# Gate weights two steps later, a gate product ahead of the statistics, and the output's mean taken off before the root

## The chip, the cores and the metric

The kernel runs on the 8 cores of one Trainium2 chip. Every core does the same work on its own two of the sixteen batches; nothing is exchanged between cores. The metric is the device time of one execution on the slowest core, in microseconds (us), as the median of several runs. Five engines work side by side on a core: TensorE (PE in the profile), VectorE (DVE), ScalarE (ACT), GpSimd (POOL) and SyncE (SP, which here only issues transfers). Each runs its own list of instructions in order, and they wait for one another through semaphores.

## The reference

One transformer block over `x` of 16 batches, 512 tokens, 128 channels, with 16 heads of 64 channels and 16 small experts:

```python
q = rmsnorm(q, q_rms_w)                       # per head, over 64 channels
k = rmsnorm(k, k_rms_w)
u_n = u / norm(u)
gate = softplus(einsum('bthd,hd->bht', k, u_n) / sqrt(D))
bias = -dist * omega_eff * gate               # an alibi whose slope depends on the key
attn = softmax(causal(q @ k.T / sqrt(D) + bias))
...
h = silu(x @ gate_w.T) * (x @ up_w.T)         # 16 experts of width 64, and a shared one of 128
routed = sum over experts of combine * (h @ down_w.T)
...
x = x + layernorm(attention(layernorm(x)))
x = x + layernorm(experts(layernorm(x)))
```

## The kernel before

A core treats its two batches one behind the other, in four stages whose instructions are written out by hand for each engine: a prologue (layer norm, transposes and the first projections of batch 0), `iteration(0)` and `iteration(1)` (attention of one batch, eight pairs of heads, with the experts of the batch before and the projections of the next in between), and a tail (projection, norm and experts of the last batch). There is no scheduler: the order on an engine is the order of the calls in the code.

**Prologue.** The projections of queries and keys for a first group of eight heads are eight pieces `qk0` 0 to 7, each of three matrix products (L935 to L937) into one of four PSUM banks in a ring, `ps_work0` to `ps_work3`. ACT squares each piece (L761) and copies it (L751), DVE sums the squares per head (L1408). After four pieces the sums are scaled (L1347) and ACT takes a logarithm (L673) and an exponential (L675), which with three small steps on DVE (`root_fixed`, L1359 to L1362) is the reciprocal root of the keys' mean square. `scale_pair` (L1421) multiplies the keys with it. PE then transposes the scaled pair (L942, piece `tk`), ACT and DVE split the result in two parts (L714, L1401), and the same is done for the queries (L1394 is the last step) ahead of the first score products (L961).

The gate needs `k @ u_n` per head. The kernel folds `Wk` and `u_n` into one 128x16 matrix `wg`: PE does it in two groups of four small products (`gate_weights`, L921, into a bank of its own), DVE copies the result out (L1342) and PE multiplies the tokens with it (piece `gl`, L1062, which waits for `wg`). The alibi slopes need a 256 KB table of key positions that SP loads (L517); POOL makes the first query pattern of it (L574). SP's list is: tokens, three weight chunks, the constants and `WkT`, then three more weight chunks (k, q, v of the second group of heads), the position rows, the expert weights.

**Tail.** The experts of the last batch run in two halves of 256 tokens. For each of nine blocks PE makes gate and up products, ACT the silu, DVE the product of the two (`late_times_up`, L1774). PE broadcasts a token's weight for each expert over 128 rows (`late_broadcast`, L1188) into banks of a ring, DVE multiplies (`late_weigh`, L1782). A bank that a product still has to be read from is not free: the fifth broadcast of the second half takes the bank of the last gate product. Then PE adds up the nine blocks for each of four tiles of 128 tokens (`late_down_tile`, L1198). The output is normalised in three parts, of tiles 0 and 1, of tile 2 and of tile 3: statistics (L1722, L1725) on DVE, `(variance + eps) ** -0.5` on POOL (L625, L628), subtract and scale (L1732) and the addition of the residual (L1801) on DVE, then a transfer by SP. Between the weighings stand the statistics `lno` of the *first* batch's output (L1276, L1279), which POOL (L560, L563, L636, L638), ACT (L871) and POOL again (L640) turn into its output; POOL's list has the roots of the three parts behind L640.

Of the kernel before, what the change touches and what calls it, by code (L numbers as in the profile page):

```python
# [15 lines left out]
P = 128  # L16
# [102 lines left out]
def build(nc, x, Wq, Wk, Wv, WkT, Wproj, k_rms_w, omega, u, router_wT, e_bias, gate_up_T, down_T,  # L119
# [29 lines left out]
    with ExitStack() as ctx:  # L149
# [273 lines left out]
        late_weighed = sem("late_weighed")  # L423
        late_down = sem("late_down")
        late_ready = sem("late_ready")

        def late_nth(name):

# [77 lines left out]
        def _(sp):  # L506
# [7 lines left out]
            for k, g in W_CHUNKS[3:]:  # L514
                src = {"q": Wq, "k": Wk, "v": Wv}[k]
                sp.dma_start(w_raw[:, w_cols(k, g)], src[:, g * BANK:(g + 1) * BANK]).then_inc(w_loaded[k, g], 16)
            sp.dma_start(rows_f[:, :], alibi_rows_in.partition_broadcast(P)).then_inc(rows_in, 16)  # L517
            for dst, c in zip(gu_raw, GU_PIECES):
                sp.dma_start(dst, gate_up_T[:, c]).then_inc(gu_in, 16)
            sp.dma_start(tri_f, tri_in.rearrange("p (e k) -> p e k", k=E)).then_inc(experts_in, 16)  # L520
# [387 lines left out]
        def _(pe):  # L908
# [194 lines left out]
            def prologue():  # L1103

                for kind, i in PROLOGUE:
                    piece(-1, kind, i)
                    if (kind, i) == ("xT", 0):
                        turn_u()
                    if (kind, i) in (("qk0", 3), ("qk0", 4)):
                        gate_weights(i - 3)  # L1110

            def iteration(t):

# [149 lines left out]
        def _(dve):  # L1263
# [371 lines left out]
            def prologue():  # L1635

                unit_u()
                for kind, i in PROLOGUE:
                    if (kind, i) == ("gl", 0):
                        gate_logits(-1, 1)  # L1640
                    else:
                        piece(-1, kind, i)
                    if (kind, i) == ("xT", 0):
                        split_w("q", 0)
                        query_scale()
                        u_columns()
                    if (kind, i) == ("qk0", 1):
                        omega_slopes()
                    if (kind, i) == ("qk0", 4):
                        gate_weights()  # L1650
                        root_fixed(-1, 1, 0, 0)
                        scale_pair(-1, 1, 0, 0)
                    if (kind, i) == ("tk", 0):
                        root_fixed(-1, 1, 0, 1)
                        scale_pair(-1, 1, 0, 1)
                        alibi_columns(-1, 1, 0)
                scale_pair(-1, 1, 1, 1)
                scale_pair(-1, 1, 1, 0)
# [131 lines left out]
                dve.wait_ge(late_down, k + 1)  # L1790
                late_statistics(f"lno_{k}", late_down_tiles(k))

            def late_output_norm(k):

                late_apply(f"lno_{k}", [attn_last[:, n, :] for n in OUT_PARTS[k]], late_down_tiles(k))

            def late_output(k):

                rows_ = slice(OUT_PARTS[k].start, OUT_PARTS[k].stop)
                dve.wait_ge(late_out, late_nth(f"lno_{k}"))  # L1800
                dve.tensor_tensor(out_last[:, rows_, :], attn_last[:, rows_, :], x1_last[:, rows_, :],  # L1801
                                  ALU.add).then_inc(late_ready, 1)

            def tail():

# [24 lines left out]
                    late_times_up(1, i)  # L1830
                for i in range(NB - 1):
                    late_weigh(0, i)
                dve.wait_ge(down_ready, nth(B - 1, -1, 1, 0))
                ln_statistics("lno", tiles(EARLIER_BANK), B - 1, -1)
                for i in range(LATE_WEIGH, NB):
                    late_times_up(1, i)
                for i in range(NB - 1):
                    late_weigh(1, i)
                late_output_stats(0)
                late_output_norm(0)  # L1840
                late_output_stats(1)
                late_output(0)
                for k in range(1, len(OUT_PARTS)):
                    if k > 1:
                        late_output_stats(k)
                    late_output_norm(k)
                    late_output(k)

            prologue()
# [70 lines left out]
```

## Time and profile before

| | us |
|---|---|
| median of 3 runs | 247.74 (247.69 to 248.82) |
| the profiled execution | 248.14 |
| its span on the slowest core (4) | 246.4 |
| its spans on the other cores | 243.1 to 245.9 |
| PE busy | 226.5 (92%) |
| DVE busy | 175.7 (71%) |
| ACT busy | 144.2 (59%) |
| POOL busy | 59.2 (24%) |

The span is the time from a core's first to its last instruction in one profiled execution. Busy times are shares of that span, added up over stages that have different limits: PE is the busiest engine of the whole, but at both ends of the span it waits for others. The granted clock is the share of full speed at which TensorE was allowed to run; 1.00 is 2.4 GHz and 0.50 is 1.2 GHz.

### The profile page before, as it was taken

How to read it: one execution, taken by the hardware profiler on the slowest of the kernel's cores; microseconds unless marked ns; L12 is line 12 of the kernel's file. 1: busy time of each engine (PE TensorE's matmuls, PEld its weight loads, DVE VectorE, ACT ScalarE, POOL GpSimd, SP SyncE). 2: the span in 40 equal slices, each digit the busy share in tenths (PEclk: the TensorE clock that was granted, in tenths of full speed). 3: DMA queues.
4: the chain of work that ended last, by engine and by line, in shares of the span. 5: the costliest groups of instructions: out<-in, count | busy, mean ns of one | idle time of the engine just before them, and what ended most of it. 6: DMA issues, size and time to landing. Idle time of an engine off the chain costs nothing.

```text
span 246.4 us, 6675 instructions; the slowest of 8 cores (243.1 to 246.4 us)
## 1 busy us (share of the span) xinstructions
PE 226.5 (92%) x2675; PEld 188.9 (77%) x2675; DVE 175.7 (71%) x491; ACT 144.2 (59%) x312; POOL 59.2 (24%) x114
## 2 busy tenths in 40 slices
PE   0697899999899999899999999999999989999891
PEld 0485678877778778688898778786877979997791
DVE  2559788859777758977618984988597576687743
ACT  2578788777697978668727768555554032433200
POOL 3251592222040320221302350403022023000232
PEclk9999999999999999999999999999999999999798
DMA  4899101000000000000000000000000000000011
GB/s 122 154 305 264 61 1 45 3 0 4 3 0 4 4 0 3 3 0 3 3 0 3 4 0 4 0 5 0 3 0 4 3 0 0 3 0 3 1 43 43
DMA packets 5230, 6.76 MB, mean 27 GB/s; under 512 B 880, under 2 KB 3312, under 8 KB 5200
## 3 DMA queue, kind: packets, MB, share of 16 engines
q1 hardware_dynamic: 4992, 6.32, 9.7%
q8 instruction: 21, 0.34, 0.6%
q14 instruction: 9, 0.07, 0.1%
q10 hardware_dynamic: 208, 0.02, 0.1%
HBM read 5.82 MB, written 0.52 MB: 26 GB/s over the span
## 4 chain that ended last, share of the span: by engine, by line
PE 68%; DVE 17%; ACT 6%; issue 4%; POOL 2%; DMA 1%; POOLq 0%; DVEq 0%; ACTq 0%
PE ps_work L992 14%; PE ps_scores L961 13%; PE ps_work L935 6%; PE ps_work L942 5%; PE ps_work L937 5%; PE ps_work L936 5%; PE ps_work L1133 3%; PE ps_scores L969 3%; PE ps_work L1073 3%; PE ps_work L1198 2%; PE ps_work L1000 2%; PE ps_scores L1142 2%; DMA xin<-in_x 1%; ACT probs L699 1%; ACT sq L761 1%
## 5 line engine op out<-in xcount | busy, mean ns | idle before, releaser
L587 POOL TENSOR_SCALAR_AFFINE_SELECT probs<-probs 128x384 f32<-128x384 f32 x64 | 31.3, 521 | 103.3 <-ACT probs L699 103.3
L699 ACT ACTIVATE probs<-ps_scores 128x384 f32<-128x384 f32 (+1 forms) x96 | 43.5, 533 | 17.5 <-PE ps_scores L969 17.5
L992 PE MATMUL ps_work<-v,probs 128*64 128x66 f32 x1280 | 40.9, 223 | 0.4 <-DVE th L1586 0.4
L992 PEld LDWEIGHTS ps_work<-v,probs 128*64 128x64 f32 x1280 | 38.7, 138 | 3.2 <-issue 2.5
L1408 DVE TENSOR_REDUCE ssq<-sq 128x8 f32<-128x512 f32 x32 | 21.4, 681 | 11.4 <-ACT sq L761 11.0
L961 PE MATMUL ps_scores<-q_lo,k_hi 64*128 64x256 f32 (+2 forms) x128 | 28.4, 440 | 0.1
L1421 DVE TENSOR_TENSOR qk<-qk,rms 128x512 f32<-128x512 f32 x32 | 23.4, 770 | 0.1
L935 PE MATMUL ps_work<-w_lo,xT_hi 128*128 128x512 f32 x48 | 21.8, 454 | 1.1 <-ACT xT_hi L794 0.9
L761 ACT ACTIVATE sq<-ps_work 128x512 f32<-128x512 f32 x32 | 19.7, 614 | 4.7 <-PE ps_work L937 3.0
L961 PE MATMUL ps_scores<-q_hi,k_lo 64*128 64x256 f32 (+2 forms) x128 | 20.8, 320 | 0.0
L961 PE MATMUL ps_scores<-q_hi,k_hi 64*128 64x256 f32 (+2 forms) x128 | 20.8, 320 | 0.0
L969 PE MATMUL ps_scores<-alibi_queries,alibi_keys 64*128 64x512 bf16 (+3 forms) x128 | 19.9, 307 | 0.0
L937 PE MATMUL ps_work<-w_hi,xT_hi 128*128 128x512 f32 x48 | 19.9, 415 | 0.0
L936 PE MATMUL ps_work<-w_hi,xT_lo 128*128 128x512 f32 x48 | 19.9, 414 | 0.0
L751 ACT ACTIVATE qk<-ps_work 128x512 f32<-128x512 f32 x32 | 19.9, 621 | 0.0
L942 PE MATMUL ps_work<-consts,qk 128*128 128x128 f32 x128 | 17.6, 279 | 1.6 <-DVE qk L1421 1.6
L961 PEld LDWEIGHTS ps_scores<-q_lo,k_hi 64*128 64x128 f32 x128 | 12.4, 190 | 7.9 <-issue 7.0
L709 ACT ACTIVATE q_hi<-ps_work,wqk 128x512 fp32r<-128x512 f32 x16 | 11.0, 690 | 12.4 <-PE ps_work L942 12.4
L1394 DVE SCALAR_TENSOR_TENSOR q_lo<-ps_work,wqk,q_hi 128x512 fp32r<-128x512 f32 x16 | 12.0, 748 | 8.1 <-ACT q_hi L709 8.1
L942 PEld LDWEIGHTS ps_work<-consts,qk 128*128 128x128 f32 x128 | 13.9, 141 | 3.2 <-issue 2.2
L1388 DVE TENSOR_TENSOR y_pair<-ps_work,rsum 128x256 f32<-128x256 f32 x32 | 13.6, 424 | 2.1
L1383 DVE RECIPROCAL rsum<-ps_work 128x4 f32<-128x4 f32 x32 | 5.7, 177 | 10.0 <-PE ps_work L992 9.8
(212 smaller groups left out, 468.4 us busy)
## 6 DMA issues: line engine op xcount, KB each, us to landing
hT<-in_gate_up_T SPq DMA_DIRECT2D x3, 256.0 KB, 7.5
dn<-in_down_T SPq DMA_DIRECT2D x1, 576.0 KB, 8.3
xin<-in_x SPq DMA_DIRECT2D x2, 256.0 KB, 3.6
hT<-in_Wk SPq DMA_DIRECT2D x2, 256.0 KB, 6.4
hT<-in_Wq SPq DMA_DIRECT2D x2, 256.0 KB, 7.0
hT<-in_Wv SPq DMA_DIRECT2D x2, 256.0 KB, 7.5
probs<-in_WkT SPq DMA_DIRECT2D x1, 512.0 KB, 7.3
wp<-in_Wproj SPq DMA_DIRECT2D x1, 512.0 KB, 8.7
```

The source lines that it names most:

```text
L587: last = pool.affine_select(out=v, in_=v, compare_op=ALU.is_ge, fill=0.0, base=0, pattern=[[0, len(cols)], [1, P]], channel_multiplier=-1)
L699: act.activation(pr[2 * (m % 2) + b][:, c0:c0 + n], ps_s[(3 * m + k) % 2][b][:, skipped:skipped + n], ACT.Exp).then_inc(exp_ready, 1)
L761: act.activation(sq[i % 2][:, :], bank(t, kind, i)[:, :], ACT.Square).then_inc(sq_ready, 1)
L935: pe.matmul(dst, lhs_hi, rhs_lo, start=True, stop=False)
L936: pe.matmul(dst, lhs_lo, rhs_hi, start=False, stop=False)
L937: return pe.matmul(dst, lhs_hi, rhs_hi, start=False, stop=True)
L942: last = pe.transpose(dst[:, n * P:(n + 1) * P], tok[:, n, 2 * m:2 * m + 2, :].rearrange("p h d -> p (h d)"), ident[:, :])
L961: pe.matmul(ps_s[n_unit % 2][b][:, c:c + n], lhs[half_of(b), keys], rhs[half_of(b), queries], start=lhs is kh and rhs is ql, stop=False)
L969: last.append(pe.matmul(ps_s[n_unit % 2][b][:, c + n - WIDTH[j]:c + n], alT[m // 4][half_of(b), keys], alQ[half_of(b), m % 4, T - WIDTH[j] ...
L992: last = pe.matmul(y[rows_, i * P:i * P + VW], pr[h % 4][:, at:at + P // 2], vg[g][:, j, c:c + VW], start=(j == 0), stop=(j == i))
L1408: dve.tensor_reduce(ssq[:, 1 - is_k(i), tile_of(i), :], sq[i % 2][:, :].rearrange("p (h d) -> p h d", d=D), AX_X, ALU.add).then_inc(ssq_re ...
L1421: dve.tensor_tensor(tokens, tokens, rms[:, g, :, 1 - is_q, in_group].unsqueeze(3).to_broadcast([P, NT, 2, D]), ALU.mult).then_inc(q_scaled ...
```

## The change

Five edits in three places.

- Prologue, PE and DVE: the two groups of `gate_weights` are issued behind `qk0` pieces 5 and 6 (before: 3 and 4). DVE's copy of `wg` moves from behind the square sum of piece 4 to behind that of piece 6; `root_fixed` stays behind piece 4 and `scale_pair` moves behind piece 5.
- Prologue, SP: the transfer of the position rows is issued behind the second chunk of `Wk`, ahead of the second chunks of `Wq` and `Wv` (before: behind all three).
- Tail, DVE: the last gate product (`late_times_up(1, 8)`) is issued ahead of the statistics `lno` (before: behind them).
- Tail, DVE: `late_output_norm` goes. A new `late_centred` subtracts the mean as soon as it is there, without waiting for POOL's root; `late_output` then scales and adds the residual in one instruction per tile. The three parts run one behind the other (before: the statistics of part 1 stood ahead of the addition of part 0).
- A new semaphore orders the last two.

```diff
@@ SP, loads
             for k, g in W_CHUNKS[3:]:
                 src = {"q": Wq, "k": Wk, "v": Wv}[k]
                 sp.dma_start(w_raw[:, w_cols(k, g)], src[:, g * BANK:(g + 1) * BANK]).then_inc(w_loaded[k, g], 16)
-            sp.dma_start(rows_f[:, :], alibi_rows_in.partition_broadcast(P)).then_inc(rows_in, 16)
+                if (k, g) == ("k", 1):
+                    sp.dma_start(rows_f[:, :], alibi_rows_in.partition_broadcast(P)).then_inc(rows_in, 16)
@@ PE, prologue
-                    if (kind, i) in (("qk0", 3), ("qk0", 4)):
-                        gate_weights(i - 3)
+                    if (kind, i) in (("qk0", 5), ("qk0", 6)):
+                        gate_weights(i - 5)
@@ DVE, prologue
                     if (kind, i) == ("qk0", 4):
+                        root_fixed(-1, 1, 0, 0)
+                    if (kind, i) == ("qk0", 5):
+                        scale_pair(-1, 1, 0, 0)
+                    if (kind, i) == ("qk0", 6):
                         gate_weights()
-                        root_fixed(-1, 1, 0, 0)
-                        scale_pair(-1, 1, 0, 0)
@@ DVE, output
-            def late_output_norm(k):
-
-                late_apply(f"lno_{k}", [attn_last[:, n, :] for n in OUT_PARTS[k]], late_down_tiles(k))
+            def late_centred(k):
+
+                dve.wait_ge(late_aggr, late_tiles(f"lno_{k}"))
+                for i, n in enumerate(OUT_PARTS[k]):
+                    last = dve.tensor_scalar(attn_last[:, n, :], late_down_tiles(k)[i], late_mv[f"lno_{k}"][:, i, 0:1], None,
+                                             ALU.subtract)
+                last.then_inc(late_less_mean, 1)
             def late_output(k):
-                rows_ = slice(OUT_PARTS[k].start, OUT_PARTS[k].stop)
-                dve.wait_ge(late_out, late_nth(f"lno_{k}"))
-                dve.tensor_tensor(out_last[:, rows_, :], attn_last[:, rows_, :], x1_last[:, rows_, :],
-                                  ALU.add).then_inc(late_ready, 1)
+                dve.wait_ge(late_rstd, late_nth(f"lno_{k}"))
+                dve.wait_ge(late_less_mean, k + 1)
+                for i, n in enumerate(OUT_PARTS[k]):
+                    last = dve.scalar_tensor_tensor(out=out_last[:, n, :], in0=attn_last[:, n, :],
+                                                    scalar=late_rs[f"lno_{k}"][:, i:i + 1], in1=x1_last[:, n, :],
+                                                    op0=ALU.mult, op1=ALU.add)
+                last.then_inc(late_ready, 1)
@@ DVE, tail
                 for i in range(NB - 1):
                     late_weigh(0, i)
+                for i in range(LATE_WEIGH, NB):
+                    late_times_up(1, i)
                 dve.wait_ge(down_ready, nth(B - 1, -1, 1, 0))
                 ln_statistics("lno", tiles(EARLIER_BANK), B - 1, -1)
-                for i in range(LATE_WEIGH, NB):
-                    late_times_up(1, i)
                 for i in range(NB - 1):
                     late_weigh(1, i)
-                late_output_stats(0)
-                late_output_norm(0)
-                late_output_stats(1)
-                late_output(0)
-                for k in range(1, len(OUT_PARTS)):
-                    if k > 1:
-                        late_output_stats(k)
-                    late_output_norm(k)
+                for k in range(len(OUT_PARTS)):
+                    late_output_stats(k)
+                    late_centred(k)
                     late_output(k)
```

On PE in the prologue, from piece 3 of `qk0` (three products into `ps_work0`) to the first transposes of keys; L921 are the gate weights, L1062 the product that uses them. Before:

```order
L937 MATMUL ps_work0<-w_hi,xT_hi 128x512
L921 MATMUL ps_scores00<-probs1,probs0 128x2 x4
L935 MATMUL ps_work1<-w_lo,xT_hi 128x512
L936 MATMUL ps_work1<-w_hi,xT_lo 128x512
L937 MATMUL ps_work1<-w_hi,xT_hi 128x512
L921 MATMUL ps_scores00<-probs1,probs0 128x2 x4
L935 MATMUL ps_work2<-w_lo,xT_hi 128x512
```

After, from the last product of piece 5 on (two lines further down in the file, so L921 is L923, L1062 is L1064 and L942 is L944):

```order
L939 MATMUL ps_work2<-w_hi,xT_hi 128x512
L923 MATMUL ps_scores00<-probs1,probs0 128x2 x4
L937 MATMUL ps_work3<-w_lo,xT_hi 128x512
L938 MATMUL ps_work3<-w_hi,xT_lo 128x512
L939 MATMUL ps_work3<-w_hi,xT_hi 128x512
L923 MATMUL ps_scores00<-probs1,probs0 128x2 x4
L937 MATMUL ps_work0<-w_lo,xT_hi 128x512
L938 MATMUL ps_work0<-w_hi,xT_lo 128x512
L939 MATMUL ps_work0<-w_hi,xT_hi 128x512
L1064 MATMUL ps_work1<-wg,xT 128x16 x4
L944 MATMUL ps_work2<-consts,qk 128x128 x4
```

The small products now stand one piece ahead of their first use, where before three pieces lay between.

On DVE at the same place, from the square sum of piece 4 to the copy of `wg` and the next scaling of sums. Before:

```order
L1408 TENSOR_REDUCE ssq<-sq 128x8
L1342 TENSOR_SCALAR wg<-ps_scores 128x16
L1359 SCALAR_TENSOR_TENSOR ms_fix<-ms_inv 128x32
L1361 TENSOR_TENSOR ms_fix<-ms_fix,msq 128x32
L1362 SCALAR_TENSOR_TENSOR rms<-ms_fix,ms_inv 128x4x8
L1421 TENSOR_TENSOR qk<-qk,rms 128x4x128
L1408 TENSOR_REDUCE ssq<-sq 128x8 x3
L1347 TENSOR_SCALAR msq<-ssq 128x32
```

After:

```order
L1410 TENSOR_REDUCE ssq<-sq 128x8
L1361 SCALAR_TENSOR_TENSOR ms_fix<-ms_inv 128x32
L1363 TENSOR_TENSOR ms_fix<-ms_fix,msq 128x32
L1364 SCALAR_TENSOR_TENSOR rms<-ms_fix,ms_inv 128x4x8
L1410 TENSOR_REDUCE ssq<-sq 128x8
L1423 TENSOR_TENSOR qk<-qk,rms 128x4x128
L1410 TENSOR_REDUCE ssq<-sq 128x8
L1344 TENSOR_SCALAR wg<-ps_scores 128x16
L1410 TENSOR_REDUCE ssq<-sq 128x8
L1349 TENSOR_SCALAR msq<-ssq 128x32
```

The copy of `wg` now stands behind the root, the scaling of the keys and two more square sums.

On DVE in the tail, from the last weighings of the first half to the first of the second; L1774 (after: L1778) is the last gate product. Before:

```order
L1782 TENSOR_TENSOR hT<-hT,ps_scores 128x256 x3
L1276 BN_STATS lno_stats<-ps_work 128x6 x4
L1279 BN_AGGR lno_mean_var<-lno_stats 128x2 x4
L1774 TENSOR_TENSOR hT<-th,ps_work 128x256
L1782 TENSOR_TENSOR hT<-hT,ps_scores 128x256 x3
```

After:

```order
L1786 TENSOR_TENSOR hT<-hT,ps_scores 128x256 x3
L1778 TENSOR_TENSOR hT<-th,ps_work 128x256
L1278 BN_STATS lno_stats<-ps_work 128x6 x4
L1281 BN_AGGR lno_mean_var<-lno_stats 128x2 x4
L1786 TENSOR_TENSOR hT<-hT,ps_scores 128x256 x3
```

The gate product and the eight statistics steps have changed places; nothing else stands between them.

## Rows read from the trace of the kernel before

**Rows 1.** Span and mean granted clock of three of the eight cores.

```profile
core 0: 245.9 us, clock 0.990
...
core 4: 246.4 us, clock 0.990
...
core 6: 243.1 us, clock 0.998
```

**Rows 2.** Timeline, core 4, PE: start, duration, engine, line, operation, count, idle time before.

```profile
27.83 0.49 PE L961 MATMUL ps_scores<-q_lo,k_hi 64*128 64x512 f32 x2
```

**Rows 3.** Timeline, core 4, PE and DVE around the wait in the tail.

```profile
229.40 0.88 DVE L1276 BATCH_NORM_STATS2 lno_stats<-ps_work 128x6 f32<-128x128 f32 x4
...
230.60 0.39 DVE L1774 TENSOR_TENSOR hT<-th,ps_work 128x256 f32<-128x256 f32 x1
...
231.04 0.48 PE L1188 MATMUL ps_work<-wT,sel 96*128 96x256 f32 x1 [1.01 <-DVE hT L1774]
...
231.33 3.73 PE L1198 MATMUL ps_work<-dn,hT 128*128 128x128 f32 x18
```

**Rows 4.** Stretches, core 4: busy us (instructions) by engine, granted clock, DMA share, GB/s.

```profile
230.50:231.00 0.50, 0.00 (x0) 0.00 (x0) 0.50 (x5) 0.00 (x0) 0.19 (x1) 1.00 0.00 0
...
231.50:232.00 0.50, 0.50 (x5) 0.50 (x4) 0.50 (x3) 0.00 (x0) 0.50 (x1) 0.50 0.00 0
```

**Rows 5.** Timeline, core 6, PE: first score product, and the tail's wait.

```profile
25.99 0.50 PE L961 MATMUL ps_scores<-q_lo,k_hi 64*128 64x512 f32 x2
...
229.40 0.38 PE L1188 MATMUL ps_work<-wT,sel 96*128 96x256 f32 x1 [1.01 <-DVE hT L1774]
229.63 2.17 PE L1198 MATMUL ps_work<-dn,hT 128*128 128x128 f32 x18
```

**Rows 6.** Timeline, core 4, output: POOL and DVE.

```profile
234.24 1.27 POOL L640 TENSOR_TENSOR normed<-normed,x 128x512 f32<-128x512 f32 x1 [1.62 <-ACT normed L871]
...
238.61 0.71 POOL L628 TENSOR_TENSOR probs<-probs,neg_half 128x2 f32<-128x2 f32 x1
...
241.53 0.41 DVE L1732 TENSOR_SCALAR sq<-ps_scores,probs 128x128 f32<-128x128 f32 x1 [0.72 <-POOL probs L628]
241.97 0.29 DVE L1801 TENSOR_TENSOR xT<-sq,xin 128x128 f32<-128x128 f32 x1
...
243.64 0.41 DVE L1732 TENSOR_SCALAR sq<-ps_scores,probs 128x128 f32<-128x128 f32 x1 [0.95 <-POOL probs L628]
```

**Rows 7.** Timeline, core 0, prologue: ACT and PE.

```profile
17.45 0.60 ACT L761 ACTIVATE sq<-ps_work 128x512 f32<-128x512 f32 x1 [0.51 <-PE ps_work L937]
...
18.42 0.23 ACT L673 ACTIVATE ms_log<-msq 128x32 f32<-128x32 f32 x1
...
19.04 0.60 ACT L761 ACTIVATE sq<-ps_work 128x512 f32<-128x512 f32 x1
...
20.23 0.96 PE L1062 MATMUL ps_work<-wg,xT 128*128 128x16 f32 x8
...
21.04 0.63 PE L942 MATMUL ps_work<-consts,qk 128*128 128x128 f32 x4
...
21.97 0.60 ACT L714 ACTIVATE k_hi<-ps_work 128x512 fp32r<-128x512 f32 x1
...
24.75 0.63 PE L942 MATMUL ps_work<-consts,qk 128*128 128x128 f32 x4 [1.64 <-DVE qk L1421]
```

**Rows 8.** Timeline, core 4, prologue: ACT, POOL and DVE.

```profile
17.45 0.60 ACT L761 ACTIVATE sq<-ps_work 128x512 f32<-128x512 f32 x1 [0.90 <-PE ps_work L937]
...
19.20 0.82 POOL L574 TENSOR_SCALAR alibi_queries<-th,consts 128x512 bf16<-128x512 f32 x1 [2.28 <-DMA th<-in_alibi_rows]
...
19.40 0.66 DVE L1362 SCALAR_TENSOR_TENSOR rms<-ms_fix,ms_inv 128x32 f32<-128x32 f32 x1
...
20.09 0.69 DVE L1421 TENSOR_TENSOR qk<-qk,rms 128x512 f32<-128x512 f32 x1
...
20.70 2.09 DVE L1408 TENSOR_REDUCE ssq<-sq 128x8 f32<-128x512 f32 x3
```

More of the change, by code:

```diff
@@ L425, in build @@
         late_ready = sem("late_ready")
+        late_less_mean = sem("late_less_mean")
         def late_nth(name):
```

## The prediction

> **What bounds the kernel now.** I read the cores' spans first, then the chain of waits of the last 29 us and of the first 32 us, then the timelines of those two stretches with a table of the granted clock, and last the same stretches on other cores. The spans [rows 1] run from 243.1 us (core 6) to 246.4 us (core 4). The profiled execution took 248.14 us, so 248.14 - 246.4 = 1.74 us lie outside the slowest span, and it stands 0.40 us above the median of 247.74. The sum below goes by core 4, core 0 (245.9) beside it, and takes the 0.40 off at the end.
>
> The change touches only the first 28 us and the last 17. Between them nothing absorbs a shift: core 4 goes from its first score product (27.83) to the late weight broadcast at 231.04 in 203.21 us, core 6 from 25.99 to 229.40 in 203.41 [rows 2, 3, 5]. What the prologue gains or loses therefore reaches the end one to one.
>
> In the last stretch PE has one wait that matters. The fifth broadcast of the second half (L1188 at 231.04) waits 1.01 us for DVE's product L1774 at 230.60, so PE had been ready at 230.03 [rows 3]. DVE was in the output statistics of the *first* batch: four L1276 from 229.40, 0.88 us, then the four aggregations. Behind the wait the granted clock is at half, 0.50 against 1.00 [rows 4], and the first down tile takes 3.73 us [rows 3]. On core 6, which waits the same 1.01 us, the same tile takes 2.17 [rows 5]. From that broadcast to the end of the span it is 246.4 - 231.04 = 15.36 us on core 4 and 243.1 - 229.40 = 13.70 on core 6: the half clock costs 1.66. After the down tiles the output normalisation is a chain of DVE, POOL, DVE, three times over [rows 6].
>
> **The product ahead of the statistics.** L1774 now runs as soon as the weighing ahead of it ends, at about 229.45, and is done by 229.85; PE's next broadcast can follow the last one at 230.03 without a wait. **-1.0 us**. The DVE work in sum is the same, so the following weighings (L1782) stay where they were. PE does the first down tile meanwhile, 2.17 as on core 6 [rows 5], to about 232.3.
>
> With the wait gone I expect the clock to stay, **-1.6** (15.36 against 13.70). Below, the bound is 0: core 6 kept its clock through the same 1.01 us wait, so the wait alone doesn't decide it. I take the full value because the clock was 1.00 up to 231.0 and at half from 231.5, so that it fell at the end of this wait [rows 4].
>
> What now runs late are those statistics, by one L1774, 0.39. Their chain on POOL ends with L640 (234.24 to 235.51), now 234.63 to 235.90. It was free; now it lies in front of the first output root on POOL: the root's long step L628 (238.61) would come 2.6 sooner, at 236.0, and the short step ahead of it at 235.7, but POOL is free only at 235.9 [rows 6]. **+0.3**.
>
> **The output normalisation.** Before, the way of one part is statistics, POOL's two root steps, L1732 (subtract and multiply, out of PSUM, 0.41), then the addition L1801 (0.29). After, the subtraction runs while POOL takes the root (L628 0.71 for the two tiles of part one, and a short step ahead of it, against 0.82 for two subtractions), and a scalar_tensor_tensor out of SBUF ends the part. No such instruction of 128x128 stands in the trace; its nearest rows are L1801 (0.29) below and L1732 (0.41) above; I take 0.31, since like L1801 it reads two SBUF tiles. From one L1732 to the next, 241.53 to 243.64, a part takes 2.11 now [rows 6]; without 0.41 + 0.29 + two hand-overs of 0.03, plus 0.31, it takes 1.68: -0.43, for parts two and three -0.86. In part one two tiles of 0.31 replace two of 0.41 ahead of the next statistics: -0.2. Together **-1.1** (bounds -0.8 with 0.41 each, -1.1 with 0.29).
>
> **The prologue.** The gate-weight products (L921, two groups of four) move from behind pieces 3 and 4 to behind pieces 5 and 6. Piece 4 then follows piece 3 at once. ACT waited 0.51 us for it on core 0 (L761 at 17.45) and 0.90 on core 4 [rows 7, 8], and the root of the keys, which begins with the logarithm L673, comes forward by that: **-0.5 and -0.9**.
>
> Against that, PE's next steps now wait for `wg`. Before, `wg` was ready when PE came to L1062 (20.23 on core 0) [rows 7]. After, DVE reaches `wg` only behind the square sums of pieces 5 and 6 and the scaling of the keys. Counted from L673: the square of piece 5 is out at 1.22 (L761 at 19.04 + 0.60, less 18.42 [rows 7]); then a square sum, the scaling and another sum, each starting 0.61 behind the one ahead (L1421 20.09 to L1408 20.70 [rows 8]), bring `wg` to about 3.1 and L1062 to 3.3, and 0.81 behind it (as 20.23 to 21.04) the turn L942 at 4.1, done with its 0.63 and read by L714 at 4.76. Before, L714 ran at 21.97 - 18.42 = 3.55. So **+1.21** from L673 on, and L714 leads the logarithm of the queries' root, their turn, and the first scores. Net +0.7 on core 0, +0.3 on core 4. The alibi rows that POOL's L574 waits for come a little sooner, as SP issues them ahead of two weight chunks; those chunks stand behind the rows' first use on POOL as well, and the pieces behind them leave SP when they did. On core 4 L1362, a 128x32 operation, took 0.66 us beside L574, as long as a square sum of sixteen times its width (L1408, 2.09 for three [rows 8]), so some 0.4 of it is waiting. Whether that goes I can't tell, as the root comes forward with the rows: 0 to -0.4, taken as 0.
>
> The new wait has a second price. PE's work ahead of L1062 is the same, so it is ready at about 20.2 as now, while `wg` comes 3.3 behind a logarithm at 17.9 on core 0 and 17.5 on core 4: an idle time of 1.0 and 0.6 us just behind small products. If the clock fell there, L1062, L942 and the next value piece (about 2 us of work) would take up to 1.6 us more, as in the tail [rows 3]. But behind the wait of 1.64 us ahead of the queries' L942 this takes 0.63, as the keys' does without a wait: the clock held [rows 7]. Bounds 0 and +1.6; I take **+0.5**, a third, since of three waits here (core 0's 1.64, core 6's 1.01, core 4's 1.01) one lost the clock.
>
> A rule speaks against this edit: the Trainium skill, TensorE: Matmul & The Clock Gate, section on psum-queue depth-cycling, says short idle times between groups of products can make the clock swing and the throughput suffer. Rows 3 and 4 agree, rows 5 and 7 don't. By the rule alone the term would be 1.6 and the time 246.3; the rival called slower below is its stronger form.
>
> **The sum.** Core 4: 246.4 - 1.0 - 1.6 + 0.3 - 1.1 + 0.3 = 243.3. Core 0 starts its tail alike: 245.9 - 1.0 - 1.6 + 0.3 - 1.1 + 0.7 = 243.2. With 1.74 outside, 245.0; with the clock's 0.5 in the prologue, 245.5; less the 0.40 by which the profiled execution lies over the median, 245.1. I say **245.2 us**, its own range 244.5 to 246.2.
>
> **Rivals.** *The prologue costs less.* The clock holds and part of the wait for `wg` is covered: 245.2 less 0.5 and up to 0.4 more, **244.5**. For it: the two equal L942 in rows 7. Against it: the order on DVE leaves no earlier place for `wg`.
>
> *The tail's clock falls anyway.* Then 1.6 stays, **246.8**. For it: the same 1.01 us wait on core 6 didn't bring it down, so something else may. Against it: the moment of the fall.
>
> *The wait only moves.* PE's broadcast is let go early but is held by the next product or weighing, so neither the 1.0 nor the 1.6 comes: 245.2 + 2.6 = **247.8**. Against it: the second broadcast in line needs a bank that a weighing frees only after the first down tile has begun, and that tile needs nothing that moved.
>
> *Slower.* The clock falls at the new wait ahead of L1062 and stays low through the turns and the first scores, where PE sets the pace from 27.83 on. Each tile's worth of 2.17 us then takes 3.73, 1.56 more; to eat the gain of 2.5 and the bound of 1.24 it must hold through about 2.4 such pieces beyond what I counted, some 5 us of PE work: **249.2** or more. For it: in the tail the low clock lasted through the whole first down tile. Against it: the queries' wait, the longer one, didn't bring it about.
>
> **How the numbers follow.** Forecast 0.52; prologue cheaper 0.20; tail's clock falls 0.14; wait moves 0.07; slower 0.07. The range takes the forecast, the cheaper prologue and the third case with it: 244.0 (the cheaper prologue and the largest output saving) to 246.9. A measurement of this kernel can tell about 0.5%, 1.24 us, from no change, so faster means below 246.5: the first two cases and a part of the third, 0.77; same 0.16; slower 0.07.
>
> **What would show it.** In the tail: no PE wait at L1188 behind the product, clock 1.00 from 230 to 236, both down tiles at about 2.17, the fall absent on all cores. In the output: parts of about 1.7 us, last instruction of 0.3; L640 ending just before the first root. In the prologue: the square of piece 4 earlier by 0.5 to 0.9, a PE wait of 0.6 to 1.0 for `wg`, L714 at 4.8 behind L673, first scores 0.3 to 0.7 later. I am wrong if the first scores come later by over 1.5, or if the first tile still takes over 3 us.

## The result, and the profile after

The changed kernel takes 245.5 us (median of 4 runs; 245.2 was forecast), the kernel before 248.01 beside it. The ratio is 0.9888, with a 95% interval of 0.9855 to 0.992: 2.0 to 3.6 us faster. The profiled execution took 245.26 us. One of the four runs, of 271.25 us, and one run in each of three experiments below fell in a slower state with a lower clock on one die: the ratios leave these runs out, the medians hold them and stand 0.2 to 0.3 us higher for it.

The page's first line and the cores' spans of the changed kernel, which answer to [rows 1]:

```profile
span 243.5 us, 6676 instructions; the slowest of 8 cores (242.0 to 243.5 us)
```

```profile
core 1: 243.5 us, clock 0.983
...
core 4: 242.9 us, clock 0.997
```

The slowest core is now core 1, and it has the lowest mean clock of all. Core 4, the slowest before, lost 3.5 us. The timeline of core 1 in the tail, with the lines that answer to [rows 3] and [rows 6] (L1190 is the broadcast, L1200 the down tiles, L642 the first batch's last addition, L627 the start of a root, L1801 the subtraction, L1810 the new last instruction):

```profile
229.94 0.42 DVE L1778 TENSOR_TENSOR hT<-th,ps_work 128x256 f32<-128x256 f32 x1
...
230.29 0.49 PE L1190 MATMUL ps_work<-wT,sel 96*128 96x256 f32 x2
...
230.63 2.17 PE L1200 MATMUL ps_work<-dn,hT 128*128 128x128 f32 x18
...
233.00 2.17 PE L1200 MATMUL ps_work<-dn,hT 128*128 128x128 f32 x18
...
235.12 1.27 POOL L642 TENSOR_TENSOR normed<-normed,x 128x512 f32<-128x512 f32 x1 [1.62 <-ACT normed L873]
...
236.47 0.19 POOL L627 TENSOR_SCALAR probs<-probs 128x2 f32<-128x2 f32 x1
...
238.56 0.35 DVE L1801 TENSOR_SCALAR sq<-ps_scores,probs 128x128 f32<-128x128 f32 x1
238.61 0.19 POOL L627 TENSOR_SCALAR probs<-probs 128x1 f32<-128x1 f32 x1 [1.17 <-DVE probs L1729]
...
239.47 0.35 DVE L1810 SCALAR_TENSOR_TENSOR xT<-sq,probs,xin 128x128 f32<-128x128 f32 x1 [0.56 <-POOL probs L630]
...
241.20 0.35 DVE L1810 SCALAR_TENSOR_TENSOR xT<-sq,probs,xin 128x128 f32<-128x128 f32 x1 [0.56 <-POOL probs L630]
```

The fourth and the fifth broadcast now stand in one row, without a wait between them, and the first down tile takes 2.17, on this core and on all the others. The clock of this stretch, the third number from the right, is now full, where it was at half in [rows 4]:

```profile
231.00:233.00 2.00, 2.00 (x21) 2.00 (x20) 1.97 (x10) 0.00 (x0) 1.20 (x2) 1.00 0.00 0
```

Two L1810 are 241.20 - 239.47 = 1.73 us apart, where two L1732 were 2.11 apart. L642 ends at 236.39, and the first root begins 0.08 later: POOL was late for it.

Now the prologue, the lines that answer to [rows 7], on core 1 and then on core 4 (L1064 is the product with `wg`, L944 the transposes, L716 the keys' first part, L963 the first score product):

```profile
16.60 0.28 ACT L675 ACTIVATE ms_log<-msq 128x32 f32<-128x32 f32 x1
...
17.21 0.95 PE L923 MATMUL ps_scores<-probs 128*128 128x2 f32 x8
...
19.83 1.60 PE L1064 MATMUL ps_work<-wg,xT 128*128 128x16 f32 x8 [0.86 <-DVE wg L1344]
...
21.27 1.09 PE L944 MATMUL ps_work<-consts,qk 128*128 128x128 f32 x4
...
25.14 1.08 PE L944 MATMUL ps_work<-consts,qk 128*128 128x128 f32 x4 [0.22 <-DVE qk L1423]
...
28.18 0.50 PE L963 MATMUL ps_scores<-q_lo,k_hi 64*128 64x512 f32 x2
```

```profile
17.64 0.23 ACT L675 ACTIVATE ms_log<-msq 128x32 f32<-128x32 f32 x1
...
20.83 1.03 PE L1064 MATMUL ps_work<-wg,xT 128*128 128x16 f32 x8 [0.30 <-DVE wg L1344]
...
21.71 0.63 PE L944 MATMUL ps_work<-consts,qk 128*128 128x128 f32 x4
...
25.13 0.63 PE L944 MATMUL ps_work<-consts,qk 128*128 128x128 f32 x4 [1.39 <-DVE qk L1423]
...
27.75 0.51 PE L963 MATMUL ps_scores<-q_lo,k_hi 64*128 64x512 f32 x2
```

The same four transposes take 1.09 on core 1 and 0.63 on core 4. From the logarithm to the first score product it is 28.18 - 16.60 = 11.58 us on core 1 and 10.11 on core 4; before, it was 8.94 to 8.96 on seven cores (9.41 on core 4, where L1362 took 0.66 us beside POOL's L574 [rows 8]). The table of stretches of core 1 shows where the rest went; the granted clock stands in the same place as above:

```profile
19.00:19.80 0.80, 0.00 (x0) 0.00 (x1) 0.80 (x4) 0.80 (x3) 0.00 (x0) 1.00 1.02 270
19.80:21.00 1.20, 1.17 (x7) 1.20 (x8) 0.70 (x2) 0.29 (x1) 0.00 (x0) 0.63 1.02 258
21.00:23.00 2.00, 2.00 (x9) 1.82 (x9) 0.29 (x2) 0.60 (x2) 0.00 (x0) 0.50 0.94 314
...
26.50:28.00 1.50, 1.50 (x9) 1.03 (x8) 1.47 (x6) 1.05 (x2) 0.75 (x2) 0.85 0.00 0
```

PE idles for 0.86 us ahead of L1064, and about 0.3 us after it has gone on its clock is at 1.2 GHz, where it stays for over 6 us. Five of the eight cores show half clock somewhere in this stretch, core 1 by far the longest. It costs core 1 1.5 us, core 0 0.4 (10.50 from logarithm to scores) and core 3 0.2 (10.32); cores 2 and 6 lose nothing by it (10.12 and 10.11). The other three kept their clock, among them core 5, which waited longer than core 1, behind the same products:

```profile
20.05 1.04 PE L1064 MATMUL ps_work<-wg,xT 128*128 128x16 f32 x8 [1.13 <-DVE wg L1344]
```

The first scores come at 27.52 in the mean of the cores, 0.44 later than before (27.08); 0.3 to 0.7 was forecast.

### The profile page after: what moved, and what is told of

It reads as the page before. It is cut to its first block, busy times and chain, and to the rows that moved or that the text cites. A ratio compares the mean times of both kernels' runs of the same rounds, so it can differ in the third digit from the quotient of the medians.

```text
span 243.5 us, 6676 instructions; the slowest of 8 cores (242.0 to 243.5 us)
## 1 busy us (share of the span) xinstructions
PE 226.4 (93%) x2675; PEld 188.7 (77%) x2675; DVE 177.0 (73%) x492; ACT 143.8 (59%) x312; POOL 59.5 (24%) x114
## 4 chain that ended last, share of the span: by engine, by line
PE 67%; DVE 15%; ACT 8%; issue 4%; POOL 3%; DMA 1%; POOLq 0%; ACTq 0%; DVEq 0%
PE ps_work L994 14%; PE ps_scores L963 12%; PE ps_work L944 6%; PE ps_work L937 6%; PE ps_work L938 5%; PE ps_work L939 5%; PE ps_work L1135 3%; PE ps_scores L971 3%; PE ps_work L1075 3%; PE ps_work L1002 2%; PE ps_scores L1144 2%; ACT probs L701 1%; DMA xin<-in_x 1%; ACT sq L763 1%; ACT qk L753 1%
## 5 line engine op out<-in xcount | busy, mean ns | idle before, releaser
L589 POOL TENSOR_SCALAR_AFFINE_SELECT probs<-probs 128x384 f32<-128x384 f32 x64 | 31.8, 529 | 103.7 <-ACT probs L701 103.7
L963 PE MATMUL ps_scores<-q_lo,k_hi 64*128 64x256 f32 (+2 forms) x128 | 28.4, 439 | 0.0
L937 PE MATMUL ps_work<-w_lo,xT_hi 128*128 128x512 f32 x48 | 22.3, 464 | 1.0 <-ACT xT_hi L796 1.0
L963 PE MATMUL ps_scores<-q_hi,k_hi 64*128 64x256 f32 (+2 forms) x128 | 20.8, 320 | 0.0
L963 PE MATMUL ps_scores<-q_hi,k_lo 64*128 64x256 f32 (+2 forms) x128 | 20.8, 320 | 0.0
L944 PE MATMUL ps_work<-consts,qk 128*128 128x128 f32 x128 | 18.6, 288 | 0.2 <-DVE qk L1423 0.2
L963 PEld LDWEIGHTS ps_scores<-q_lo,k_hi 64*128 64x128 f32 x128 | 12.5, 190 | 7.7 <-issue 7.0
L944 PEld LDWEIGHTS ps_work<-consts,qk 128*128 128x128 f32 x128 | 14.5, 147 | 2.0 <-issue 1.1
```

The costliest lines, as they stand in the source:

```text
L589: last = pool.affine_select(out=v, in_=v, compare_op=ALU.is_ge, fill=0.0, base=0, pattern=[[0, len(cols)], [1, P]], channel_multiplier=-1)
L937: pe.matmul(dst, lhs_hi, rhs_lo, start=True, stop=False)
L944: last = pe.transpose(dst[:, n * P:(n + 1) * P], tok[:, n, 2 * m:2 * m + 2, :].rearrange("p h d -> p (h d)"), ident[:, :])
L963: pe.matmul(ps_s[n_unit % 2][b][:, c:c + n], lhs[half_of(b), keys], rhs[half_of(b), queries], start=lhs is kh and rhs is ql, stop=False)
```

## The experiments

All are compared with the kernel before, measured beside them (247.6 to 247.9 us); the ratio is that of the runs, with its 95% interval. Spans of steps are from the profiled executions, each core by itself: "logarithm to scores" is from L673 (L675) to the first score product, "scores to tile" from there to the first down tile, "tile to end" from there to the end of the span.

**One part at a time.** First the gate product alone:

```diff
+                for i in range(LATE_WEIGH, NB):
+                    late_times_up(1, i)
                 dve.wait_ge(down_ready, nth(B - 1, -1, 1, 0))
                 ln_statistics("lno", tiles(EARLIER_BANK), B - 1, -1)
-                for i in range(LATE_WEIGH, NB):
-                    late_times_up(1, i)
```

> The kernel before, with the last gate product ahead of the first batch's statistics and nothing else. Theory (the 1.0 us wait of PE brings the clock down): no wait at L1188 behind L1774, both down tiles at 2.17 on all eight cores, so -1.2 for the wait and -1.6 on the six cores that lost the clock; the first output root then stands behind L640, +0.4. Sum about -2.3 us, 245.7. Rival 1 (the clock falls for another reason): first tile still 3.4 to 3.8 on most cores, -0.8 us. Rival 2 (the wait only moves): no change.

Measured: 245.68 us, ratio 0.9896 (0.987 to 0.9922). The timeline of core 0, tail:

```profile
228.46 0.49 PE L1188 MATMUL ps_work<-wT,sel 96*128 96x256 f32 x2
...
228.79 2.17 PE L1198 MATMUL ps_work<-dn,hT 128*128 128x128 f32 x18
...
233.30 1.27 POOL L640 TENSOR_TENSOR normed<-normed,x 128x512 f32<-128x512 f32 x1 [1.62 <-ACT normed L871]
...
234.66 0.19 POOL L625 TENSOR_SCALAR probs<-probs 128x2 f32<-128x2 f32 x1
```

The wait is gone and the tile takes 2.17 on all eight cores. Scores to tile is 202.0 to 202.3 us, where before it was 203.2 to 203.6: -1.2. Tile to end is 13.8 to 13.9, where before it was 14.7 to 15.1 on the six cores that had lost the clock and 13.44 and 13.47 on the two that had not: the clock gives 1.6 and L640, which now ends just ahead of the first root, takes 0.4 back. By itself this edit is worth about as much as the whole change, as the theory said; both rivals fall.

Second, the output normalisation alone:

```diff
-                late_output_stats(0)
-                late_output_norm(0)
-                late_output_stats(1)
-                late_output(0)
-                for k in range(1, len(OUT_PARTS)):
...
+                for k in range(len(OUT_PARTS)):
+                    late_output_stats(k)
+                    late_centred(k)
                     late_output(k)
```

> The kernel before, with the new order of the output normalisation alone. Theory: the wait of 1.0 us and the slow first tile stay, L640 is long done when the first root is due, parts two and three take 1.72 each in place of 2.1 to 2.2, first part about 0.1 to 0.2 less, last instruction 0.35: -1.0 us, about 247.0. Rival (the new last instruction out of SBUF is as dear as what it saves, or POOL and DVE hold each other up): within 0.3 us of before.

Measured: 246.71 us, ratio 0.9956 (0.9939 to 0.9974), so about -1.1. Seven cores still run the first tile in 3.5 to 4.0; on core 6, which kept its clock, tile to end is 12.53 against 13.47 before: -0.94 by itself.

Third, the gate weights alone, on PE and DVE:

```diff
-                    if (kind, i) in (("qk0", 3), ("qk0", 4)):
-                        gate_weights(i - 3)
+                    if (kind, i) in (("qk0", 5), ("qk0", 6)):
+                        gate_weights(i - 5)
...
-                        gate_weights()
                         root_fixed(-1, 1, 0, 0)
+                    if (kind, i) == ("qk0", 5):
                         scale_pair(-1, 1, 0, 0)
+                    if (kind, i) == ("qk0", 6):
+                        gate_weights()
```

> The kernel before, with the gate weights two pieces later on PE and DVE and nothing else. Theory: the keys' logarithm comes 0.5 to 0.9 earlier, the way from there to the first score product takes 1.2 us more (8.95 to 10.1), and some cores run the stretch behind the new wait at half clock, 0.4 to 1.4 more: +0.3 to +1.2 us, about 248.6. Rival 1 (the wait for wg is hidden by ACT's other work): -0.5. Rival 2 (the clock falls for long): over +2.

Measured: 249.21 us, ratio 1.0048 (1.0029 to 1.0067): slower by about 1.2. Logarithm to scores is 10.1 us on the three cores that got off lightly and 11.55 to 11.60 on five, whose clock was at half from the product with `wg` on. Against 8.95 before, nothing of the wait for `wg` is hidden.

Fourth, the position rows alone:

```diff
-            sp.dma_start(rows_f[:, :], alibi_rows_in.partition_broadcast(P)).then_inc(rows_in, 16)
+                if (k, g) == ("k", 1):
+                    sp.dma_start(rows_f[:, :], alibi_rows_in.partition_broadcast(P)).then_inc(rows_in, 16)
```

> The kernel before, with the position rows ahead of two weight chunks in SP's list and nothing else. Theory: POOL's first pattern (L574) comes 0.5 to 1.5 us earlier, which nobody waits for; the time stays, 0 to -0.3 us, since on some cores DVE's L1362 no longer meets L574. Rival (the weight chunks that come later hold up POOL's splits or the second group of heads): slower by 0.3 or more.

Measured: 247.86 us, ratio 1.0 (0.9985 to 1.0015). No change, as expected. This profile shows something else well: here six of eight cores kept their clock in the tail in spite of the wait and ended at 242.4 to 243.7, and two lost it and ended at 245.9 and 246.1. The time is that of the slowest core, so the six gain nothing.

**The change without its prologue**, so the two tail edits together; against the changed kernel:

```diff
-                if (k, g) == ("k", 1):
-                    sp.dma_start(rows_f[:, :], alibi_rows_in.partition_broadcast(P)).then_inc(rows_in, 16)
+            sp.dma_start(rows_f[:, :], alibi_rows_in.partition_broadcast(P)).then_inc(rows_in, 16)
...
-                    if (kind, i) in (("qk0", 5), ("qk0", 6)):
-                        gate_weights(i - 5)
+                    if (kind, i) in (("qk0", 3), ("qk0", 4)):
+                        gate_weights(i - 3)
...
                     if (kind, i) == ("qk0", 4):
+                        gate_weights()
                         root_fixed(-1, 1, 0, 0)
-                    if (kind, i) == ("qk0", 5):
                         scale_pair(-1, 1, 0, 0)
-                    if (kind, i) == ("qk0", 6):
-                        gate_weights()
```

> The changed kernel with the prologue of before (gate weights and position rows back in their places), so the two tail edits together. Theory: -1.2 (wait), -1.6 (clock), -1.0 (output), +0.4 (L640 ahead of the first root) = -3.4 us against before, about 244.4, so faster than the changed kernel by what its prologue costs, 0.3 to 1.0. Rival (the prologue edits gain): slower than the changed kernel's 245.5.

Measured: 244.03 us, ratio 0.9845 (0.9831 to 0.9858), some 1.5 us faster than the whole change (245.5; by the ratios 1.1, and 1.8 against the changed kernel as it was measured again below). The cores end within 241.5 to 242.3. So the prologue edits cost 1.1 to 1.8 us here, and the gate weights alone 1.2 (0.7 to 1.7), where the forecast had 0.8 to 1.2.

**What in the prologue costs.** PE takes the keys' transposes ahead of the product with `wg`; DVE keeps the order of the changed kernel:

```diff
-PROLOGUE = [...] + [("gl", 0), ("tk", 0), ("v0", 0), ("v0", 1), ("tq", 0)]
+PROLOGUE = [...] + [("tk", 0), ("gl", 0), ("v0", 0), ("v0", 1), ("tq", 0)]
...
-                for kind, i in PROLOGUE:
+                for kind, i in PROLOGUE[:9] + [PROLOGUE[10], PROLOGUE[9]] + PROLOGUE[11:]:
```

> The changed kernel with PE doing the keys' transposes (L944) ahead of the product with wg (L1064); DVE's order is kept. Theory (the wait for wg is the prologue's cost): the way from the keys' logarithm to the first score product goes back from 10.1 to about 9.0 us while the logarithm stays early: -1.1 against the changed kernel, about 244.4. Rival (the square sums on DVE set the queries' root, not the wait for wg): no change.

Measured: 243.95 us, ratio 0.984 (0.9827 to 0.9853). Prologue, core 5:

```profile
17.86 0.23 ACT L675 ACTIVATE ms_log<-msq 128x32 f32<-128x32 f32 x1
...
20.56 0.60 PE L944 MATMUL ps_work<-consts,qk 128*128 128x128 f32 x4
...
21.05 1.03 PE L1064 MATMUL ps_work<-wg,xT 128*128 128x16 f32 x8
...
27.12 0.50 PE L963 MATMUL ps_scores<-q_lo,k_hi 64*128 64x512 f32 x2
```

L1064 now comes behind the transposes and waits for nothing. From the logarithm to the first scores it is 27.12 - 17.86 = 9.26 us, and 9.18 to 9.35 on the other cores, where it was 8.95 before the change and 10.1 or more with it. So the order "product with `wg`, then keys" was the cost, and the square sums on DVE were at most the 0.3 that is left.

Then the gate-weight products go back to pieces 3 and 4 on PE alone, DVE as changed. The wait for `wg` stays, but dense pieces stand ahead of it:

```diff
-                    if (kind, i) in (("qk0", 5), ("qk0", 6)):
-                        gate_weights(i - 5)
+                    if (kind, i) in (("qk0", 3), ("qk0", 4)):
+                        gate_weights(i - 3)
```

> The changed kernel with PE's gate-weight products back behind pieces 3 and 4, DVE's order kept as changed. The wait for wg stays, dense projection pieces stand ahead of it in place of small products. Theory (the order on DVE makes the wait, the wait can bring the clock down): the logarithm comes 0.5 to 0.9 later, the wait for wg is 0.9 to 1.5 us, the clock falls on some cores: +0.5 to +0.9 against the changed kernel, 246.2. Rival (the small products bring the clock down, not the wait): the clock stays on all cores and the time is 245.5 or less.

Measured: 245.79 us, ratio 0.9925 (0.9909 to 0.994), and the changed kernel itself in the same comparison:

> The changed kernel once more beside the other three, for a comparison on one chip: 245.5, first tile 2.17 on all eight cores, and half clock behind the wait for wg on some cores, not always the same ones.

245.67 us, ratio 0.9917 (0.9902 to 0.9932). So the two can't be told apart in time. With the products back, on core 4 of the profiled execution:

```profile
19.64 0.40 PE L939 MATMUL ps_work<-w_hi,xT_hi 128*128 128x512 f32 x1
...
21.41 1.04 PE L1064 MATMUL ps_work<-wg,xT 128*128 128x16 f32 x8 [1.37 <-DVE wg L1344]
...
22.30 0.64 PE L944 MATMUL ps_work<-consts,qk 128*128 128x128 f32 x4
...
25.71 0.63 PE L944 MATMUL ps_work<-consts,qk 128*128 128x128 f32 x4 [1.38 <-DVE qk L1423]
```

The wait is 1.37 us, longer than the 0.86 behind which core 1 lost its clock above, and in this execution all eight cores keep theirs. The logarithm comes at 17.70 in the mean of the cores, against 17.13 in the changed kernel beside it: that is the gain of 0.57 that the later products give.

But this is one execution of six. The other five have no trace, only the mean clock of each core, and in each of them one to four cores, 13 of 40, stand at 0.993, where the profiled one has 0.999 or more. These cores end last, at 243.8 to 244.6 us. In the traces of the changed kernel a core that fell to half clock in the prologue has a mean of 0.993 or less, and one that didn't 0.996 or more. Taken so, 38 of 64 cores lost their clock in eight executions of the changed kernel, 12 of them as far as core 1 (0.983 or less), and here 13 of 48, none of them as far. So with the small products late the loss is more frequent and longer, and the clock is lost without them too; whether the 13 fell at the wait for `wg` or at the one of 1.38 us behind it, no trace shows. Of the theory the later logarithm, the wait and the fall on some cores came out, but not its time: against the changed kernel beside it the difference is 0.1 us and not 0.5 to 0.9, as that kernel loses its clock more often. The rival, by which the clock stays on all cores, holds for the profiled execution alone.

**What L640 costs.** POOL takes the first output root ahead of L640:

```diff
+                late_rsqrt("lno_0")
                 pool.wait_ge(earlier_out, NT)
                 pool.tensor_tensor(normed[:, :, :], normed[:, :, :], x1[:, :, :], ALU.add).then_inc(out_ready, 1)
-                for name in list(LATE)[4:]:
+                for name in list(LATE)[5:]:
                     late_rsqrt(name)
```

> The changed kernel with POOL taking the first output root ahead of L640 (the first batch's last addition). Theory: the first root no longer stands behind L640, -0.4, and L640 then delays the second root by about 0.1: -0.3 us against the changed kernel, about 245.2. Rival (L640 in its new place delays the second root as much): no change.

> The changed kernel with both edits, the keys' transposes ahead of the product with wg and the first output root ahead of L640. Theory: the two add up, -1.4 against the changed kernel, about 244.1. Rival (one of the two is covered): -0.3 to -1.1.

Measured: 246.09 us, ratio 0.9932 (0.9914 to 0.995), and 244.35 us, ratio 0.9856 (0.9842 to 0.9869). Without this edit it was 245.5 and 243.95. The intervals overlap, but tile to end says it on every core: 13.45 to 13.56 us in the first of them against 12.86 to 13.02 in the changed kernel, 0.6 more. The timeline of the first of them, core 0 (L643 is L640):

```profile
235.96 0.70 POOL L630 TENSOR_TENSOR probs<-probs,neg_half 128x2 f32<-128x2 f32 x1
236.63 1.27 POOL L643 TENSOR_TENSOR normed<-normed,x 128x512 f32<-128x512 f32 x1
236.70 1.61 DVE L1811 SCALAR_TENSOR_TENSOR xT<-sq,probs,xin 128x128 f32<-128x128 f32 x2 [0.45 <-POOL probs L630]
...
238.82 0.19 POOL L627 TENSOR_SCALAR probs<-probs 128x1 f32<-128x1 f32 x1 [0.92 <-DVE probs L1730]
```

The first root is no longer held up, but the new last instruction of part one then starts 0.07 behind POOL's addition and takes 1.61 us for its two tiles, where 0.61 is its time alone: it stands until POOL is done, and the second root comes 3.13 behind the first in place of 2.14. Both theory and rival had looked at POOL's queue alone. The Trainium skill, SBUF — State Buffer, section on the two separate sides, says that a GpSimd operation that reads SBUF and a DVE operation with two SBUF inputs exclude each other on a shared port for the whole instruction. The trace agrees: 1.61 against 0.61.

So the addition has to be done earlier, which means earlier statistics. They go into an idle time of DVE ahead of the seventh gate product of the second half, 0.97 us on core 4 of the changed kernel:

```profile
225.76 0.42 DVE L1778 TENSOR_TENSOR hT<-th,ps_scores 128x256 f32<-128x256 f32 x1 [0.97 <-ACT th L882]
```


```diff
                 for i in range(4, LATE_WEIGH):
                     late_times_up(1, i)
+                    if i == 5:
+                        dve.wait_ge(down_ready, nth(B - 1, -1, 1, 0))
+                        ln_statistics("lno", tiles(EARLIER_BANK), B - 1, -1)
```

> The changed kernel with the first batch's output statistics moved further up, into DVE's idle time of 0.97 us ahead of the seventh gate product of the second half. Theory (L640 holds up the first output root by 0.4, and the second by 1.0 of DVE's time when it is moved behind that root): L640 ends some 4 us ahead of the first root and meets no instruction of DVE with two SBUF inputs at the end; -0.4 against the changed kernel, 245.1. Rival (1.27 us of statistics in a gap of 0.97 delay the weighings and PE): no gain, or +0.3.

> The changed kernel with the statistics in that idle time and with the keys' transposes ahead of the product with wg. Theory: both gains, -0.4 and -1.5, about 243.5, the lowest of all. Rival (the gap is too short): 244.0 as with the transposes alone.

Measured: 245.4 us, ratio 0.9906 (0.9888 to 0.9925), and 243.81 us, ratio 0.9836 (0.9819 to 0.9852). The first of them, core 2:

```profile
225.18 0.88 DVE L1278 BATCH_NORM_STATS2 lno_stats<-ps_work 128x6 f32<-128x128 f32 x4
...
231.16 1.28 POOL L642 TENSOR_TENSOR normed<-normed,x 128x512 f32<-128x512 f32 x1 [2.76 <-ACT normed L873]
...
235.97 0.19 POOL L627 TENSOR_SCALAR probs<-probs 128x2 f32<-128x2 f32 x1 [3.52 <-DVE probs L1729]
...
236.98 0.61 DVE L1810 SCALAR_TENSOR_TENSOR xT<-sq,probs,xin 128x128 f32<-128x128 f32 x2 [0.46 <-POOL probs L630]
```

POOL is free 3.5 us ahead of the root, and tile to end is 12.45 to 12.54 us on all cores against 12.86 to 12.94 of the changed kernel beside it: the 0.4 is real in every tail. In the time of the slowest core it shows as 0.3 at most, which these runs can't tell from nothing; the loss of clock in the prologue, which differs from core to core, is the likely reason. With the transposes first as well, tile to end is 12.5 again on all cores, and the time is 1.9 us below that of the changed kernel beside it (245.67), with a ratio wholly below that one's. It is the lowest time of all, but by 0.1 against the transposes alone (243.95, ratio 0.984), which the intervals can't tell apart: that both gains add up is shown in the cores' steps, not in the time.

## Why the prediction came out right, point by point

| term | forecast, us | measured, us | where |
|---|---|---|---|
| wait at the broadcast | -1.0 | -1.2 | scores to tile, gate product alone |
| clock in the tail | -1.6 | -1.6 | tile to end, 15.05 (core 7) and 13.44 (core 3) before |
| L640 ahead of the first root | +0.3 | +0.4 | gate product alone; statistics early |
| output normalisation | -1.1 | -0.94 | core 6, output alone |
| logarithm earlier | -0.5 to -0.9 | -0.57 | mean of eight cores, products back |
| longer way behind it | +1.21 | +1.17 | 8.95 to 10.1, cores with full clock |
| prologue's clock | +0.5 | 0 to +1.5 by core, 0.6 of the time | profile after; +1.5 on core 1, the slowest |
| position rows | 0 | 0 | rows alone |

The tail was read right: the product behind another batch's statistics made the wait, and with the wait went the half clock. Over all profiled executions here the first tile is slow on 23 of 32 cores where the wait stands (the kernel before, and three experiments) and on none of 80 where it doesn't. The rivals "the tail's clock falls anyway" and "the wait only moves" are out by the first experiment, "the prologue costs less" by the fifth.

Four steps were off in size or in reason.

- The last instruction was priced at 0.31, by L1801. It takes 0.35, and the subtraction 0.35 where L1732 took 0.41. With a hand-over more, a part takes 1.73 where 1.68 was forecast, and the sum -0.94 where -1.1 was; it lies within the bounds of -0.8 and -1.1 (the forecast's own figures give 1.66 for the part, and -0.7 and -1.2 for the bounds).
- The wait gave 1.2 and not 1.0, since the broadcast also runs close behind the one ahead of it once it needn't wait. For the same reason L640 took 0.4: the root was due earlier by that much more. The forecast's own figures (POOL free at 235.9, the short step due at 235.7) gave 0.2 and not the 0.3 in its sum.
- The prologue's clock was the right term with the right bounds, and 0.5 came near its size, but "a third of the upper end, by the share of waits that lost the clock" was no way to get it, so that is luck. What counts is by how much the slowest core ends later. If each core's way from logarithm to scores is cut back to 10.1, core 1 ends at 242.0 in place of 243.5, core 0 at 242.9, and core 4 is the last at 242.9: by this estimate the clock cost 0.6 us of this execution's time, though it cost core 1 1.5, since the logarithm of core 1 had been the earliest of the eight (16.60). Worked out alike it is 0.8 in the changed kernel's second profile, 0.3 and 0 with the statistics early and with the root first, and 1.4 with the gate weights alone. Nor does the length of the wait, by which I had weighed it, decide: behind the same small products 1.13 us kept the clock on core 5 and 0.86 lost it on core 1. The Trainium skill, TensorE: Matmul & The Clock Gate, section on psum-queue depth-cycling, says that frequent short idle times between groups of products can make the clock swing, at a cost in throughput. The trace agrees on core 1 (+1.5); cores 4, 5 and 7, which waited 0.30, 1.13 and 0.51 us and kept their clock, show that not every such idle time does it.
- The 0.40 us taken off, because the profiled execution stood above the median, is neither borne out nor refuted: it brought the sum from 245.5 to 245.1, and the changed kernel's profiled execution took 245.26 us, between two others of 244.72 and 245.73, while its second measurement gave 245.67.

That 245.2 came so near is luck in another place too: two misses cancel. The prologue cost 1.1 to 1.8 us where 0.8 to 1.2 was forecast, and the two tail edits measured together gave 3.8 us, 0.5 more than their four terms in the table add up to. In that profile the cores are within 0.8 us of each other, where they were 3.3 apart before; whether that is the 0.5 was not tried.

What also stays open: why, with the same wait and the same work ahead of it, one core loses the clock and the next one doesn't. The rows of cores 1 and 5 ahead of the wait look alike.

## What to carry to other kernels

Look for work of another stage that stands in one engine's list ahead of the product that the bounding engine waits for; a wait of 1 us there cost 2.8, because the clock went with it. Don't put a product whose input comes late ahead of work that could go on without it: the order of two PE steps in the prologue was worth some 1.5 us, and the change as it stands gives that away. Where a result is that of the slowest of eight cores, a loss that hits some of them can count as if it hit all: with the position rows alone two cores lost their clock in the tail of the profiled execution, which took 247.83 us, hardly less than the 248.14 with six. It counts for less where it hits a core that was ahead, as in the prologue.

## What was not expected of the hardware

- Neither the length of a wait nor the work ahead of it decides by itself whether the clock falls behind it. In the tail 1.01 us lost it on six of eight cores. Behind groups of two-column products 0.86 us lost it on core 1, for over 6 us, and 1.13 kept it on core 5. Behind dense products 1.37 kept it on eight of eight cores of the one execution with a trace, while by their mean clock 13 of 40 cores lost it in the five others; in the kernel before, 1.64 us ahead of the queries' transposes kept it on all eight, and of the four experiments with that old prologue one core in one of them lost it.
- A DVE instruction that reads two SBUF tiles stood still until a POOL addition was done: 1.61 us in place of 0.61. Moving POOL's work out of a root's way put it in DVE's.
